# A recommender tower on one core: the fifth hot field, the order of weight folds, and the place of tile 6's z

## The diff under test

Three things are moved. The fifth hot field (number 4, one-hot matrix in u_mem) is compared ahead of `early_r(1)`, and multiplied ahead of tile 1 (bank 7 in place of bank 1), with its result kept ahead of tile 1's drains. On VectorE, `early_r(0)` and the folds of class 1 come sooner, and TensorE's turns of the other weights wait for the last folds by themselves. In tile 6, TensorE makes `z2_first` ahead of `hidden2`, and ends z of tile 6 there rather than between tile 7's class 1 and class 0 sums.

```diff
--- before.py
+++ after.py
@@ -33,7 +33,7 @@
 HOT_CHUNKS = 8
 
 HOT_GROUPS = ((0, 1), (2,), (3,), (4,), (5, 6), (7,))
-HOT_BANKS = (7, 6, 5, 1, 6, 5)
+HOT_BANKS = (7, 6, 5, 7, 6, 5)
 HOT_PARTS = 2
 assert sorted(ORDER) == list(range(FIELDS)) and [i for g in HOT_GROUPS for i in g] == list(HOT)
 
@@ -111,6 +111,8 @@
 REST_UNITS = 2
 UNITS = REST_UNIT + REST_UNITS
 
+
+LATE_ROWS = TILES - 2
 
 Y_SETS = TILES // Q
 
@@ -829,29 +831,31 @@
             within_m(0).then_inc(folds, 1)
             early_l(0)
             make_one_hot(2, (1,))
+            early_r(0)
             dve.wait_ge(folds, 2)
             two_of_b(M0, MS, 1)
             two_of_m_by_b(1)
             within_m(1)
-            early_r(0)
+
+            s_m_m()
+            s_m_b(0).then_inc(folds, 1)
             two_of_b(0, SS, 0)
             two_of_s(M0, MS, W_P2 + SM, MS, 0)
-            two_of_s(B0, BS, W_XB, BS, 0)
-            s_m_m()
-            s_m_b(0).then_inc(folds, 1)
             dve.wait_ge(folds, 3)
+            s_m_b(1).then_inc(folds, 1)
+            two_of_s(B0, BS, W_XB, BS, 0).then_inc(folds, 1)
+            dve.wait_ge(folds, 5)
             two_of_b(0, SS, 1)
             two_of_s(M0, MS, W_P2 + SM, MS, 1)
-            two_of_s(B0, BS, W_XB, BS, 1)
-            s_m_b(1).then_inc(folds, 1)
+            two_of_s(B0, BS, W_XB, BS, 1).then_inc(folds, 1)
 
             turn_s(1)
             make_one_hot(3)
             early_s(1)
             early_m(1)
             early_l(1)
+            make_one_hot(4)
             early_r(1)
-            make_one_hot(4)
             make_one_hot(5)
             make_one_hot(6)
             add_dense(0, 0)
@@ -1016,14 +1020,14 @@
                         pe.wait_ge(hot_kept, len(HOT_GROUPS))
                     sums_fill(g, t, k)
 
-                if not first:
+                if not first and t <= LATE_ROWS:
                     z2_last(g, t - 1)
                     z1(g, t - 1, z_ps[:, 0, :]).then_inc(z_made, 1)
                 sums_fill(g, t, P2_FILLS)
                 sums_fill(g, t, P2_FILLS + 1)
                 if first:
 
-                    hot(3)
+                    pe.wait_ge(hot_kept, 4)
                 hidden1(g, t - 1, first)
                 if first:
 
@@ -1033,9 +1037,16 @@
                 if first:
                     pe.wait_ge(hot_kept, 5)
                 z2_packed(g, t)
-
-                hidden2(g, t - 1)
-                z2_first(g, t)
+                if LATE_ROWS <= t < TILES - 1:
+                    z2_first(g, t)
+                    hidden2(g, t - 1)
+
+                    z2_last(g, t)
+                    z1(g, t, z_ps[:, 0, :]).then_inc(z_made, 1)
+                else:
+
+                    hidden2(g, t - 1)
+                    z2_first(g, t)
                 if first:
                     hot(5)
                 if HOT0 <= t < HOT0 + len(WARM):
@@ -1060,6 +1071,9 @@
             pe.wait_ge(folds, 4)
             pe.wait_ge(bank_drained, fill(0, 1, 0))
             for k in range(TURNS):
+                if k == PACKED_TURNS:
+
+                    pe.wait_ge(folds, 6)
                 if k >= 3:
                     pe.wait_ge(turn_kept, k - 2)
                 for i, unit in enumerate(TURN_ORDER[4 * k:4 * k + 4]):
@@ -1077,6 +1091,8 @@
             z2_packed(0, 0, start=False)
             z2_last(0, 0)
             z1(0, 0, z_ps[:, 0, :]).then_inc(z_made, 1)
+
+            hot(3)
             pe.wait_ge(top_loaded, 16 * 2)
             tile(0, 1, first=True)
             for t in range(HOT0, TILES):
@@ -1195,7 +1211,6 @@
                 for k in range(P2_FILLS, len(FILLS)):
                     drain(g, t, k)
                     if k == P2_FILLS + 1 and first:
-                        keep_hot(3)
                         keep_hot(4)
                     if k == P2_FILLS + 2:
                         keep_h1(g, t - 1)
@@ -1234,6 +1249,7 @@
             first_columns(0, 1)
             last_columns(0, 1)
             keep_z(0, 0)
+            keep_hot(3)
             tile(0, 1, first=True)
             for t in range(HOT0, TILES - 1):
                 tile(0, t)
```

## What the kernel has to compute

```python
def _cin_layer(x_prev, x0, W, b):
    return jnp.einsum('bik,bjk,hij->bhk', x_prev, x0, W) + b[None, :, None]

e = jnp.stack([tbl_0[ids[:, 0]], ..., tbl_25[ids[:, 25]]], axis=1)   # 1024 x 26 x 32
x1 = _cin_layer(e, e, W1, b1)          # W1: 128 x 26 x 26
x2 = _cin_layer(x1, e, W2, b2)         # W2: 128 x 128 x 26
z = jnp.sum(jnp.concatenate([x1, x2], axis=1), axis=-1)              # 1024 x 256
h = jnp.concatenate([z, dense_ctx], axis=1)
h = jnp.maximum(h @ W_top1 + b_top1, 0.0)      # 512
h = jnp.maximum(h @ W_top2 + b_top2, 0.0)      # 256
y = h @ W_top3                                 # 1024 x 1
```

## The kernel as it stood

| | |
|---|---|
| time, median of 3 runs | 242.25 us (241.25 to 243.17) |
| the profiled execution's own time | 243.41 us |
| its span | 241.6 us, 9269 instructions |
| TensorE matmul busy | 223.0 us (92%) |
| VectorE busy | 158.3 us (66%) |
| ScalarE busy | 126.1 us (52%) |
| GpSimd busy | 154.1 us (64%) |
| gathers, line 525 | 155, 984 ns each; 46.3 us between them is "issue" |
| granted TensorE clock | 1.00 |

### One profiled run, no edit

One profiled execution on the slowest core, in us unless ns is written; L12 is line 12 of the kernel. 1 busy time (PEld: TensorE's weight loads), 2 busy tenths in 40 slices (PEclk: granted clock), 3 DMA queues, 4 the chain that ended last, 5 costly groups with the idle time before them and its releaser, 6 DMA issues.

```text
span 241.6 us, 9269 instructions
## 1 busy us (share of the span) xinstructions
PE 223.0 (92%) x4107; PEld 199.5 (83%) x4107; DVE 158.3 (66%) x438; ACT 126.1 (52%) x236; POOL 154.1 (64%) x162
## 2 busy tenths in 40 slices
PE   0699989877897999999999999999999999999995
PEld 0266548777697788999999999999999999999994
DVE  6979699999938999993792099059319707911001
ACT  0277765458655503662674376258439626735221
POOL 5777777787777777777777777777777774000000
PEclk9999999999999999999999999999999999999999
DMA  6960463223460341312130213213122221210200
GB/s 129 341 211 15 107 201 90 70 53 61 96 174 16 69 115 25 74 20 58 21 81 14 64 26 69 54 24 78 32 47 46 46 61 18 62 38 15 61 4 1
DMA packets 15043, 16.80 MB, mean 70 GB/s; under 512 B 4977, under 2 KB 12866, under 8 KB 15003
## 3 DMA queue, kind: packets, MB, share of 16 engines
q1 hardware_dynamic: 10043, 13.66, 20.8%
q0 software_dynamic: 4960, 2.55, 7.2%
HBM read 10.51 MB, written 0.00 MB: 44 GB/s over the span
## 4 chain that ended last, share of the span: by engine, by line
PE 63%; POOL 21%; issue 7%; DMA 5%; ACT 2%; DVE 0%; SPq 0%; POOLq 0%
POOL rows L525 21%; PE banks L927 19%; PE banks L918 13%; PE banks L910 12%; PE banks L966 4%; PE banks L992 4%; PE banks L958 3%; PE banks L959 3%; DMA sums<-sums 2%; DMA rows<-in_tbl,idx 2%; PE banks L948 1%; ACT sums L1165 1%; PE banks L1105 1%; PE banks L1003 1%; DMA idx<-in_ids 1%
## 5 line engine op out<-in xcount | busy, mean ns | idle before, releaser
L525 POOL DMA_INDIRECT rows<-in_tbl,idx x155 | 152.5, 984 | 48.0 <-issue 46.3
L1165 ACT ACTIVATE sums<-banks 75x504 f32<-75x504 f32 (+2 forms) x72 | 49.8, 702 | 39.5 <-PE banks L918 24.8
L927 PE MATMUL banks<-sums,wr_mem 115*128 115x128 f32 (+3 forms) x496 | 60.4, 278 | 0.2
L927 PEld LDWEIGHTS banks<-sums,wr_mem 115*128 115x128 f32 (+3 forms) x496 | 57.2, 192 | 1.3 <-issue 0.3
L1137 ACT ACTIVATE blocks<-feats 32x640 f32<-32x640 f32 (+1 forms) x64 | 36.3, 568 | 12.8 <-DVE banks L626 12.0
L743 DVE TENSOR_TENSOR h_sb<-banks,h_dense 128x512 f32<-128x512 f32 x7 | 4.8, 689 | 52.8 <-PE banks L959 52.8
L910 PE MATMUL banks<-blocks,pairs 128*75 128x72 f32 x512 | 36.1, 230 | 2.5 <-ACT blocks L1137 2.5
L918 PE MATMUL banks<-blocks,pairs 64*59 64x54 f32 (+1 forms) x2048 | 36.8, 219 | 1.7 <-issue 1.2
L910 PEld LDWEIGHTS banks<-blocks,pairs 128*75 128x75 f32 x512 | 35.4, 148 | 3.5 <-issue 2.0
L918 PEld LDWEIGHTS banks<-blocks,pairs 64*59 64x59 f32 (+1 forms) x2048 | 33.6, 132 | 5.0 <-issue 2.5
L643 DVE TENSOR_TENSOR pairs<-banks,feats 128x512 f32<-128x512 f32 (+3 forms) x32 | 33.8, 1056 | 0.0
(11 more groups left out here) (81 smaller groups left out, 219.5 us busy)
## 6 DMA issues: line engine op xcount, KB each, us to landing
rows<-in_tbl,idx POOLq DMA_INDIRECT x155, 4.1
sums<-sums SPq DMA_DIRECT2D x8, 216.0 KB
hot_tables<-in_tbl SPq DMA_DIRECT2D x8, 125.0 KB
sums<-sums SPq DMA_DIRECT2D x8, 120.0 KB
wr_mem<-in_w_t SPq DMA_DIRECT2D x1, 896.0 KB, 8.3
wr_mem<-in_w_t SPq DMA_DIRECT2D x1, 768.0 KB, 6.2
hot_idx<-in_hot_ids SPq DMA_DIRECT2D x2, 384.0 KB, 5.6
sums<-sums SPq DMA_DIRECT2D x8, 90.0 KB
```

Source lines behind the costliest of these rows:

```text
L525: pool.indirect_dma_start(rows[t % 2][:, f * K:(f + 1) * K], None, tables[f], bass.IndirectOffsetOnAxis(ap=idx[t % 2][:, f:f + 1], axis=0) ...
L927: last = pe.matmul(z_ps[:, 1, :], wr[0:n, unit, :], sums[0:n, unit, :], start=(start and unit == units[0]), stop=(unit == Z2_LAST[-1]))
L1165: act.activation(sums[0:ROWS[c], UNIT0[c]:UNIT0[c] + COLS[c], :].rearrange("w c (h n) -> w h c n", h=HALVES)[:, :, :, r0 * QH:(r0 + n) * Q ...
```

## A guess before measuring

TensorE, busy 92%, and GpSimd's unpausing gathers set the pace. Of tile 2's 2.8 us gain, tile 6's rows allow 2.2, tile 7's 0.5; with z's new wait and work, about 0.5 us gained: 241.6 us, range 239.5 to 243.2.

## Timing with the edit

Slower: a run takes 1.4% more time than it did.

The changed kernel took 245.78 us (median of 6 runs, 244.24 to 247.39) beside 242.2 us for the kernel before (median of 6, 241.25 to 243.17): a ratio of 1.0142 with a 95% interval of 1.0095 to 1.019, or 3.4 us more. The profiled execution has a span of 244.2 us against 241.6 us, 2.6 us of the 3.4. The forecast was 241.6 us, and the time lies outside its range and on the other side. All ratios in this document compare undisturbed runs alone, so a ratio can differ by some tenths of a per cent from the quotient of the two medians beside it.

The account below looks back on a forecast made before the run.

Parts of the forecast that it names:

- the early gain: Tile 2's start: about 3.2 us leaves TensorE's path, tile 1's sums start about 0.4 us later; net some 2.8 us earlier.
- the term put at nothing: GpSimd's 155 gather issues never pause, so the last tiles' rows arrive at times the change does not move.
- The cost of z: Tile 6's z ended before tile 7's sums: new wait about 1.4 us, then 3.4 us paid; 1.6 us net.
- in the stretch where it would otherwise wait for tile 7's rows: Before tile 7's sums: TensorE pays 3.4 us for z (2.72 us block and z1) where it would wait anyway.
- an estimate of 4.5 us at most: Last gather issued at 201.89, its rows transposed at 206.38 without a wait: landing taken as at most 4.5 us.
- where the prediction allowed 0.5: Late tiles: tile 6's rows allow about 2.2 us of the 2.8, tile 7's only about 0.5 us.
- a later start of tile 1: Tile 1: the fifth field's 5.12 us comparison fits VectorE's gap but for about 0.4 us, delaying tile 1's sums.
- VectorE's gap of 4.71 us: Tile 1: VectorE stands idle 4.71 us before the last rows land; the 5.12 us comparison is moved there.

## Looking back

### Why the prediction was wrong

The change made the kernel 3.4 us slower (245.78 us against 242.2 us, ratio 1.0142), where 241.6 us had been forecast. Two causes make up the sum. The larger is that z of tile 6 is ended ahead of tile 7's sums: with that part alone the kernel took 1.9 us more (ratio 1.0078, interval 1.0045 to 1.0112). The other is the new order of the weight folds on VectorE: with tile 6's order put back the change still cost 1.4 us (ratio 1.0060), and with the folds' order put back too it cost nothing (ratio 0.9994, interval 0.9962 to 1.0025). 1.9 and 1.4 are 3.3 of the 3.4 us.

**Which steps failed.** The prediction let tile 2 start 2.8 us sooner, let 2.2 us of that reach tile 6, and took off about 1.7 us for the new order of tile 6's z: 0.5 us gained. The step that failed is the first, the early gain: it was not there at all. The second is the term put at nothing: the gathers' times were taken as fixed, and the new order of folds moved them, for 1.4 us. The cost of z, 1.9 us, was nearly right. Of the 3.9 us between the gain forecast and the loss measured, about 2.2 are the early gain, 1.4 the folds and 0.2 the z.

**Tile 6's z: the mechanism was right, and nothing paid for it.** The prediction said that TensorE would wait about 1.4 us for the moved sums, pay 3.4 us for z there, and save the same work later. The trace shows the wait, 1.21 us, ended by the DMA of the sums. From tile 6's last fill to tile 7's class 0 sums it took 16.0 to 16.5 us in the six traces with the old order of tile 6, and 17.9 and 18.2 us in the two with the new. What failed is where z was put: "in the stretch where it would otherwise wait for tile 7's rows". There was no such wait in any of the six traces with the old order. The prediction had it from an estimate of 4.5 us at most between the last gather and its rows' use, applied as if it were the landing itself. With the hot field alone VectorE used these rows 2.65 us after the gather, without a wait, and tile 7's sums started 1.7 us sooner than in the trace of before, where the prediction allowed 0.5. So a plain exchange was left, the same work sooner at the price of a wait.

**The fifth hot field: 2.8 us forecast, nothing measured.** The prediction took 3.2 us off TensorE's path and charged 0.4 us for a later start of tile 1. Alone, the hot field left the time where it was (ratio 1.0008, interval 0.9979 to 1.0037). The comparison did fit into VectorE's gap there (68.37 to 73.2 us). But TensorE's products are only moved, 2.8 us of them, and what they can gain is in the main TensorE's own idle time ahead of tile 1's sums: 1.63 us in one trace of the old order, 0.30 us in another. Tile 2's sums started at 103.97 us in the one and at 102.05 us in the other, with the same program up to there, and at 102.01 us with the hot field moved. The prediction read the first of the two, an execution of 243.41 us where the median is 242.2 us. VectorE's gap of 4.71 us, read as a constant, was 3.59 us in the second trace.

**The gap itself moved.** In the whole change VectorE waited for tile 1's third group of rows (4.28 us, until 70.28) and not for the fourth. The comparison then stood between the two groups, and the fourth was turned at 77.19 instead of 73.25. TensorE waited 2.16 and 0.91 us for the comparison and 1.01 us for blocks. A sooner place for the comparison, ahead of the third group and with tile 6's order put back, gave nothing in time, though (1.0057 against 1.0060 with the place of the change). What held that kernel back is the next point.

**The rows' arrival was taken as fixed, and it was not.** The prediction began with times of arrival "that the change does not move". With the new order of folds GpSimd's gathers beside them took 1.97 to 2.73 us each, where the kernel before had mostly 1.2 to 1.3 and one of 2.14, and the last gather was issued at 204.36 us instead of 201.89. Summed over the gathers issued between 40 and 60 us, what they took beyond the usual 0.944 us is 3.3 us in each of four traces with the old order of folds, and 4.6 to 6.3 us in four with the new. The prediction was right that the late tiles can hang on these rows: with tile 6's order put back and the comparison ahead of the third group, TensorE waited 2.10 us for tile 6's blocks, and the chain there ran through the gathers and their landing (3.82 us). With the folds put back (and the comparison one group later), the last gather went out 1.8 us sooner (202.12 against 203.93), there was no wait, and the end came 1.9 us sooner (spans of 240.8 and 242.7 us) though tile 2's sums had started at the same time. In the profiled run of the whole change this limit is hidden, since tile 2 was already late at 104.45 us. How the 1.4 us divide in the whole change between late gathers and the comparison behind late rows was not measured apart.

**What stays open.** The same 89 adds run in both orders, and with either order 50 of them were run in one piece of 11.0 us; with class 1's folds first the gathers beside them were slower. Which adds do it, and by what, is not shown. The Trainium skill, "SBUF — State Buffer", section "SBUF: two separate sides", says that VectorE and GpSimd share a pair of ports, held for a whole instruction, and that a VectorE operation with two inputs in SBUF meets a GpSimd operation that reads SBUF. Here the adds have both inputs in SBUF, the gathers read their row numbers there, and they slow down beside the adds (0.94 us alone, up to 2.73 us beside them), which agrees. Why one order holds the gathers longer than the other no run here shows. The later start of the third group's rows may also owe something to the loads of ids, which came 2.7 us sooner; but they came as soon in the kernel with the hot field, tile 0's last rows sooner and the old order of folds (61.85 us), which lost nothing, so by themselves they are no cause of the time.

**The clock, once.** With tile 0's last rows and the folds alone the kernel lost 3.7 us, more than the 1.4 us that they cost beside the hot field. There TensorE stood idle for 3.92 us, the granted clock fell to 0.50 and tile 1's first 64 products took 6.86 us instead of 4.51. These 2.35 us are about the difference between 3.7 and 1.4 (an estimate, from one trace). The Trainium skill, "TensorE: Matmul & The Clock Gate", section "What's actually happening", names two states, half the pulses when idle and all when busy; the 0.50 agrees with it. With the hot field's products added, and nothing else, ten runs show a clock of 0.999 to 1.00. They are worth nothing by themselves and save this here: two parts of a change cannot always be priced one by one.

### What to carry to other kernels

Work moved ahead of a wait gains about the idle time of its own engine in front of that wait and no more, so read that row, and read it in more than one execution. Before a block is moved to the far side of a DMA, add up what it waits for there: here 1.2 us of waiting bought nothing, since no wait stood on the other side. And an engine that never pauses, here GpSimd with 155 gathers 0.3 us apart, can be a second critical path: a reordering on another engine that slowed a few gathers by 0.5 to 1.5 us each came back as 1.4 us at the end of this kernel.

### What was unexpected on the hardware

- A gather takes 0.94 us on GpSimd over most of the kernel. Beside VectorE's adds in SBUF most took 1.2 to 2.1 us in one order of the adds and most 1.8 to 2.8 us in the other. The sum of what they lost was the same, 3.3 us, in four traces of the first order.
- One and the same program, up to tile 6, started tile 2's sums at 103.97 and at 102.05 us in two profiled executions. A difference of 2 us at a single point of two traces shows nothing by itself; the distance from tile 6's last fill to tile 7's class 0 sums in one trace was steadier (16.0 to 16.5 us in six traces).
- In 3.92 us without a product TensorE's granted clock fell to 0.50 (1.2 GHz), and about the next 5 us of products ran at it, until nearly 82 us (in the kernel with tile 0's last rows and the folds alone).
